# Second-layer attention of a two-layer vision tower: folded weights, transposed scores and one exponential per bank

## The edit

The query and key weights of a group are multiplied once into one 128x128 matrix (`aqk`), and the value and output weights into another (`mvo`); the biases ride along as a row of ones. The normalised rows are written by `centre` into a padded layout `xp`; their transpose is the key side (`kt`), and only a query side (`qt`) is projected. The scores are formed twice: in rows, four banks for four heads' positions, for the maximum alone, and then transposed, keys on the partitions, from a query side (`qm`) from which the maximum has been subtracted; the row of ones carries it, after `nmax` is transposed on TensorE. ScalarE takes four exponentials of 128x384 without bias and accumulation, and they are already in the layout that the value product needs, so the transposes of the probabilities and their copies go. The value product runs on the padded rows themselves, and row sums come from four matmuls with a matrix of ones. VectorE then takes the reciprocal of the sums over 128x384 (`divide`) and multiplies with it; GpSimd's multiplication over the probabilities goes. The tiles in PSUM share eight banks, with waits between their users (`bank[:, O]`, `SUM`, `X`, `Q` are the banks 0 to 3 of the row scores, `NEG` and `Y` the banks 4 and 5 of the transposed ones). The loops are written out instead of using `Fori`. The splitting of the last feed-forward's weights moves from the end of the phase to the middle of it, its subtractions to GpSimd. In the first feed-forward the attention weights arrive in 4 transfers that the host has padded, instead of 34, and the clearing of their tiles goes.

The core of the diff, with the new functions; the lines that it removes stand in the listing above.

```diff
@@ attention_phase, tiles @@
+        GL = GR * L
+        XBUF, KBUF = 5, 3
...
+        qm = sb("qm", [128, GR, L])
+        nmax = sb("nmax", [L, GR, ROWS, 32])
+        probs_t = [sb(f"probs_t{q}", [L, ROWS, GL]) for q in range(2)]
+        ones = sb("ones", [L, 32])
+        rinv = sb("rinv", [128, GR, L])
         ot = sb("ot", [128, GR, L])
...
+        aqk = sb("aqk", [128, GR, 128])
+        mvo = sb("mvo", [128, GR, D])
+        bank = psum("bank", [128, 8, BANK])
+        O, SUM, X, Q, NEG, Y = range(6)
+        def groups(b):
+            return bank[:, b, 0:GL].rearrange("m (g l) -> m g l", g=GR)
...
@@ gpsimd @@
...
+            for i in range(XBUF):
+                nc.gpsimd.memset(xp[i][:], 0.0).then_inc(set_up, 1)
+                pool.wait_ge(set_up, 2 * i + 1)
+                nc.gpsimd.memset(xp[i][:, :, :, ONE], 1.0).then_inc(set_up, 1)
+            nc.gpsimd.memset(ones[:], 1.0).then_inc(set_up, 1)
+            nc.gpsimd.memset(nmax[:], 0.0).then_inc(set_up, 1)
+            for k in range(B):
+                rstd_of(k)
+                if k == B // 2 + 6:
+                    pool.wait_ge(w1_hi, 1)
+                    nc.gpsimd.tensor_tensor(w1[:, 3, :], raw1[:, 0, :], f32(w1[:, 0, :]), ALU.subtract)
+                if k == B // 2 + 8:
+                    nc.gpsimd.tensor_tensor(w1[0:64, 4, :], raw1[0:64, 1, :], f32(w1[0:64, 1, :]), ALU.subtract)
+                if k == B // 2 + 12:
+                    pool.wait_ge(w2_hi, 1)
+                    nc.gpsimd.tensor_tensor(w2[:, :, 1, :], raw2[:], f32(w2[:, :, 0, :]), ALU.subtract)
@@ vector @@
+            def row_max(k):
+                dve.wait_ge(s_ready, k + 1)
+                for p in range(ROWS):
+                    nc.vector.tensor_reduce(nmax[:, :, p, ONE], groups(p), AX.X, ALU.max,
+                                            negate=True).then_inc(nmax_ready, 1)
+            def add_to_h(k):
+                dve.wait_ge(y_in_bank, k + 1)
+                nc.vector.tensor_tensor(h[:, k, :], bank[:, Y, 0:D], h[:, k, :], ALU.add).then_inc(h_added, 1)
+            def variance(k):
                 nc.vector.bn_stats(stats[:], h[:, k, :])
                 dve.drain()
...
+                nc.vector.bn_aggr(mv[:, k % 2], stats[:]).then_inc(aggr_step, 1)
                 dve.wait_ge(aggr_step, k + 1)
...
+                nc.vector.tensor_scalar(mv[:, k % 2, 1:2], mv[:, k % 2, 1:2], EPS_LN, None, ALU.add).then_inc(var_ready, 1)
+            def subtract_max(k):
+                dve.wait_ge(nmax_in_bank, k + 1)
+                nc.vector.tensor_tensor(qm[:], groups(NEG), qt[k % 2][:], ALU.add).then_inc(qm_ready, 1)
+            def divide(k):
+                dve.wait_ge(o_in_bank, k + 1)
+                nc.vector.reciprocal(rinv[:], groups(SUM)).then_inc(rinv_ready, 1)
+                dve.wait_ge(rinv_ready, k + 1)
+                nc.vector.tensor_tensor(ot[:], groups(O), rinv[:], ALU.mult).then_inc(ot_ready, 1)
+            def centre(k):
                 dve.wait_ge(rstd_ready, k + 1)
...
+                q = k % 2
+                nc.vector.tensor_scalar(xp[k % XBUF][:].rearrange("l g p d -> l (g p) d")[:, :, 0:HD],
+                                        h[:, k, :].rearrange("l (i d) -> l i d", i=H), mv[:, q, 0:1], rstd[:, q:q + 1],
+                                        ALU.subtract, ALU.mult).then_inc(xp_ready, 1)
+            for t in range(FIRST, LAST):
+                if 0 <= t + 1 < B:
+                    row_max(t + 1)
+                if t + 5 == STORED:
+                    dve.wait_ge(cls_stored, 16 * NCLS)
+                if 0 <= t + 5 < B:
+                    variance(t + 5)
+                if t == FIRST:
+                    dve.wait_ge(set_up, 2 * XBUF + 2)
+                if 0 <= t - 1 < B:
+                    divide(t - 1)
+                if 0 <= t + 4 < B:
+                    centre(t + 4)
+                if 0 <= t + 1 < B:
+                    subtract_max(t + 1)
+                if 0 <= t - 1 < B:
+                    add_to_h(t - 1)
@@ scalar @@
...
+            def take_kt(k):
+                act.wait_ge(x_in_bank, k + 1)
+                nc.scalar.activation(kt[k % KBUF][:], groups(X), ACT.Copy).then_inc(kt_ready, 1)
+            def take_qt(k):
+                act.wait_ge(q_in_bank, k + 1)
+                nc.scalar.activation(qt[k % 2][:], groups(Q), ACT.Copy).then_inc(qt_ready, 1)
+            def exps(k):
+                act.wait_ge(st_ready, k + 1)
+                for p in range(ROWS):
+                    nc.scalar.activation(probs_t[k % 2][:, p, :], bank[:, ROWS + p, 0:GL], ACT.Exp).then_inc(exp_ready, 1)
+            act.wait_ge(aqk_in_bank, 1)
+            nc.scalar.activation(aqk[:], bank[:, 0:GR, 0:128], ACT.Copy, scale=SCALE).then_inc(aqk_ready, 1)
+            act.wait_ge(mvo_in_bank, 1)
+            nc.scalar.activation(mvo[:], bank[:, ROWS:ROWS + GR, 0:D], ACT.Copy).then_inc(mvo_ready, 1)
+            for t in range(FIRST, LAST):
+                if 0 <= t < B:
+                    exps(t)
+                if 0 <= t + 3 < B:
+                    take_kt(t + 3)
+                if 0 <= t + 2 < B:
+                    take_qt(t + 2)
...
@@ tensor @@
+            def fold_weights():
                 for g in range(GR):
+                    ins = nc.tensor.matmul(bank[:, g, 0:128], att["wq"][:, g, :], att["wk"][:, g, :], start=True,
+                                           stop=True)
+                ins.then_inc(aqk_in_bank, 1)
+                for g in range(GR):
+                    ins = nc.tensor.matmul(bank[:, ROWS + g, 0:D], att["wv"][:, g, :], att["wo"][:, g, :], start=True,
+                                           stop=True)
+                ins.then_inc(mvo_in_bank, 1)
+            def scores(k):
+                pe.wait_ge(qt_ready, k + 1)
+                pe.wait_ge(kt_ready, min(k + 2, B))
+                if k >= 3:
+                    pe.wait_ge(ot_ready, k - 2)
                 for g in range(GR):
                     for p in range(ROWS):
+                        rows = slice(32 * p, 32 * p + 32)
+                        ins = nc.tensor.matmul(bank[:, p, L * g:L * g + L], qt[k % 2][rows, g, :],
+                                               kt[k % KBUF][rows, g, :], start=True, stop=True)
+                ins.then_inc(s_ready, 1)
+            def scores_t(k):
+                pe.wait_ge(qm_ready, k + 1)
+                if k >= 2:
+                    pe.wait_ge(h_added, k - 1)
+                if k > 0:
+                    pe.wait_ge(exp_ready, ROWS * k)
+                for g in range(GR):
+                    for p in range(ROWS):
+                        rows = slice(32 * p, 32 * p + 32)
+                        ins = nc.tensor.matmul(bank[:, ROWS + p, L * g:L * g + L], kt[k % KBUF][rows, g, :],
+                                               qm[rows, g, :], start=True, stop=True)
+                ins.then_inc(st_ready, 1)
+            def attend(k, scored):
+                pe.wait_ge(exp_ready, ROWS * (k + 1))
+                pe.wait_ge(nmax_ready, ROWS * (scored - 1) + 1)
+                for g in range(GR):
+                    for p in range(ROWS):
+                        nc.tensor.matmul(bank[32 * p:32 * p + 32, O, L * g:L * g + L], xp[k % XBUF][:, g, p, :],
+                                         probs_t[k % 2][:, p, L * g:L * g + L], start=True, stop=True)
+                pe.wait_ge(nmax_ready, ROWS * (scored - 1) + 2)
+                for p in range(ROWS):
+                    ins = nc.tensor.matmul(bank[32 * p:32 * p + 32, SUM, 0:GL], ones[:], probs_t[k % 2][:, p, :],
+                                           start=True, stop=True)
                 ins.then_inc(o_in_bank, 1)
 
+            def transpose_x(k, scored):
+                if k == 0:
+                    pe.wait_ge(aqk_ready, 1)
+                pe.wait_ge(xp_ready, k + 1)
+                if scored > 0:
+                    pe.wait_ge(nmax_ready, ROWS * (scored - 1) + 3)
+                if k > 0:
+                    pe.wait_ge(kt_ready, k)
                 for g in range(GR):
+                    ins = nc.tensor.transpose(groups(X)[:, g], xp[k % XBUF][:, g].rearrange("l p d -> l (p d)"), ident[:])
+                ins.then_inc(x_in_bank, 1)
+            def project_q(k, scored):
+                pe.wait_ge(kt_ready, k + 1)
+                if k > 0:
+                    pe.wait_ge(qt_ready, k)
+                if scored > 0:
+                    pe.wait_ge(nmax_ready, ROWS * scored)
+                for g in range(GR):
+                    ins = nc.tensor.matmul(groups(Q)[:, g], aqk[:, g, :], kt[k % KBUF][:, g, :], start=True, stop=True)
+                ins.then_inc(q_in_bank, 1)
+            def transpose_nmax(k, weighted):
+                pe.wait_ge(nmax_ready, ROWS * (k + 1))
+                if k == 0:
+                    pe.wait_ge(mvo_ready, 1)
+                if weighted > 0:
+                    pe.wait_ge(exp_ready, ROWS * (weighted - 1) + 1)
```

(172 more changed lines are left out.)

128 lines of the change are left out of this document (5 added, 123 removed).

## What the kernel has to compute

```python
def _L1_attn_ref(x, W_qkv, b_qkv, W_out, b_out):     # x: layer-normalised, 32 x 128 x 192
    HEAD, HD = 12, 16
    xh = x.reshape(b, n, h, hd)
    qkv = jnp.einsum('bnhd,hde->bnhe', xh, W_qkv) + b_qkv   # a 16 x 48 weight for each head
    q, k, v = jnp.split(qkv, 3, axis=-1)
    scores = jnp.einsum('bihd,bjhd->bhij', q, k) / jnp.asarray(f, x.dtype) ** 0.5
    p = jax.nn.softmax(scores, axis=-1)
    attn = jnp.einsum('bhij,bjhd->bihd', p, v)
    return attn.reshape(b, n, f) @ W_out + b_out
...
h = h + _L1_attn_ref(_layernorm(h, axis=-1), L1_attn_W_qkv, L1_attn_b_qkv, L1_attn_W_out, L1_attn_b_out)
```

## Where the time went without the edit

| | |
|---|---|
| median of 3 runs | 1191.52 us (1190.88 to 1193.19) |
| profiled execution | 1195.88 us, span of its trace 1193.9 us |
| TensorE busy / weight loads | 1111.1 us (93%) / 939.6 us (79%) |
| VectorE busy | 900.9 us (75%) |
| ScalarE busy | 675.1 us (57%) |
| GpSimd busy | 472.5 us (40%) |
| mean granted TensorE clock | 0.961 |

### One profiled run, no edit

The page is one execution under the profiler, slowest core; times in us unless marked ns, Lnnn a source line. Parts: engine busy times, 40 slices in busy tenths (PEclk is TensorE's granted clock), DMA queues, the critical chain, the costliest instruction groups (busy, mean ns, idle before and its releaser), DMA issues. The chain is left out here.

```text
span 1193.9 us, 21904 instructions
## 1 busy us (share of the span) xinstructions
PE 1111.1 (93%) x7640; PEld 939.6 (79%) x7640; DVE 900.9 (75%) x1680; ACT 675.1 (57%) x2368; POOL 472.5 (40%) x332
## 2 busy tenths in 40 slices
PE   2799999999999999999958999979999999969998
PEld 1477787787787777778648999878888888859998
DVE  6877878878878788776888995156788887648884
ACT  1465465455455455546525665145788888846664
POOL 2645655655555554354343221003444444411110
PEclk9899999999999999999988997796999999979999
DMA  8854355355345441000008000001000000000001
GB/s 208 210 103 91 72 103 99 69 99 105 70 90 107 79 81 27 1 1 1 1 4 210 10 0 0 1 5 61 1 0 0 0 0 0 1 1 21 26 26 33
DMA packets 26180, 60.21 MB, mean 50 GB/s; under 512 B 4307, under 2 KB 17350, under 8 KB 25734
## 3 DMA queue, kind: packets, MB, share of 16 engines
q0 software_dynamic: 7056, 38.54, 16.9%
q1 hardware_dynamic: 19062, 20.86, 6.9%
HBM read 55.94 MB, written 3.15 MB: 49 GB/s over the span
## 5 line engine op out<-in xcount | busy, mean ns | idle before, releaser
L498 ACT ACTIVATE probs<-s_ps,nmax 128x128 f32<-128x128 f32 x384 | 134.4, 372 | 141.1 <-DVE nmax L356 141.1
L598 PE MATMUL s_ps<-ys,xt 96*128 96x512 f32 x384 | 183.3, 599 | 0.0
L619 PE MATMUL ring<-w,xs 128*128 128x512 f32 (+1 forms) x640 | 164.9, 380 | 1.5 <-ACT probs_t L492 1.5
L1477 ACT ACTIVATE probs_a<-s_ps_a,nmax_a 128x128 f32<-128x128 f32 x384 | 136.0, 392 | 50.5 <-DVE nmax_a L1406 50.4
L1358 POOL TENSOR_TENSOR probs_a<-probs_a,rinv_a 128x768 f32<-128x768 f32 x64 | 94.0, 1469 | 127.1 <-DVE rinv_a L1418 127.1
L619 PEld LDWEIGHTS ring<-w,xs 128*128 128x128 f32 x640 | 115.7, 192 | 25.3 <-ACT probs_t L492 1.7
L245 POOL TENSOR_TENSOR rstd<-mv,nhalf 128x1 f32<-128x1 f32 x32 | 61.1, 1909 | 184.7 <-DVE mv L314 184.7
L1097 ACT ACTIVATE gf_f<-hid_ps_f,b 128x256 f32<-128x256 f32 x192 | 79.4, 464 | 92.8 <-PE hid_ps_f L1176 89.7
L625 PE MATMUL o_ps<-g,probs_t 128*128 128x192 f32 x768 | 130.2, 326 | 1.0 <-ACT probs_t L492 1.0
L598 PEld LDWEIGHTS s_ps<-ys,xt 96*128 96x128 f32 x384 | 73.9, 192 | 67.1 <-issue 63.0
L1174 PE MATMUL hid_ps_f<-xs_f,w 128*128 128x256 f32 x768 | 121.1, 290 | 5.4 <-DVE xs_f L942 5.4
(11 more groups left out here) (187 smaller groups left out, 2435.8 us busy)
## 6 DMA issues: line engine op xcount, KB each, us to landing
wte_acc<-in_wte POOLq DMA_DIRECT2D x49, 768.0 KB, 9.7
cls_a<-in_a SPq DMA_DIRECT2D x10, 576.0 KB, 12.0
out<-h SPq DMA_DIRECT2D x16, 192.0 KB, 2.0
x_pad<-in_x SPq DMA_DIRECT2D x2, 1152.0 KB, 26.4
raw<-in_ffn_w SPq DMA_DIRECT2D x4, 384.0 KB, 7.0
g<-in_w_o SPq DMA_DIRECT2D x1, 1152.0 KB, 9.4
g<-in_w_o SPq DMA_DIRECT2D x2, 576.0 KB, 12.9
probs<-in_w_o SPq DMA_DIRECT2D x1, 1152.0 KB, 18.4
```

The costliest lines, as they stand in the source:

```text
L498: ins = nc.scalar.activation(probs[:, q, i, :], s_ps[:, j, L * (i % HG):L * (i % HG) + L], ACT.Exp, bias=nmax[:, q, i:i + 1], accum_out=rs ...
L598: ins = nc.tensor.matmul(s_ps[:, j, :], xt[q][:, c, :], ys[:, c, HG * j:HG * j + HG, :].rearrange("p h l -> p (h l)"), start=False, stop=( ...
L619: nc.tensor.matmul(ring[b][:, 0:hi - lo], stack[i], w5[:, i, lo:hi], start=(i == 0), stop=False)
L1477: ins = nc.scalar.activation(probs[:, q, GR * p + g, :], s_ps[:, p, L * g:L * g + L], ACT.Exp, bias=nmax[:, q, p, g:g + 1], accum_out=rsum ...
```

## Expected

A second-attention round through VectorE and TensorE was to take 7.7 to 8.2 us against 7.3, adding 13 to 29 us over 32 images, less 5 us from fill and drain: 1205 us, range 1163 to 1240 us.

## On the chip

The edit cost 3.4% of the run time.

The kernel after takes 1232.62 us (1231.77 to 1233.80, 4 runs) against 1191.20 us before on the same chip: ratio 1.0345, 95% interval 1.0327 to 1.0363.

What follows compares the result with a forecast made beforehand.

Steps and rivals of the forecast that it cites:

- who binds, and the chain: Second attention: TensorE set the pace before; VectorE enters the path, next scores wait for the divided output behind the output projection.
- 7.3 us for an image: Second attention before the change: 42 reductions in 150 us, two an image, some 20.6 images, 7.3 us each.
- the round at the full clock: Second attention after the change: one image's chain of VectorE and TensorE work sums to 7.7 to 8.2 us.
- The reciprocal: VectorE's division in each round: 4.8 ns per further element from two small reciprocals, carried to 384, about 2.0 us.
- the projection, put at 0.95: Output projection on TensorE in each second-attention round: about 0.95 us exposed.
- maxima and statistics: VectorE in each round: four maxima of 384 elements, 2.0 us, and statistics, 0.8 us.
- the scores, put at up to 1.5: Scores on TensorE in each round: 1.0 to 1.5 us with four row groups at once.
- the 0.4 us of handoffs: Handoffs between engines in each second-attention round: 0.4 us.
- The sum of 13 to 29 us: Second attention: rounds 0.4 to 0.9 us above 7.3 us add 13 to 29 us over 32 images.
- a lower one: TensorE idles in each round, and a lower granted clock would add to the time; no size given.
- fill and drain: Start and end of the phase: weight splitting no longer delays the last feed-forward, giving back an estimated 5 us.
- The rival that the reciprocal is fast: Reciprocal at 384 elements takes 0.56 us, round about 6.5 us, time about 1165 us; chance of faster 0.35.

## Looking back

### Why the prediction was right about the round and wrong about the time

**The main cause.** The change made the second attention a serial round. TensorE forms the scores of an image; VectorE takes their maxima, works out statistics, and divides for an earlier image, 2.55 us for the reciprocal over 128x384 elements and 0.56 us for the multiplication; TensorE, which works in program order and is done with its other work by then, waits about 2 us for this in front of the output projection, and the next scores stand behind that projection. An image takes 7.97 and 9.09 us in turn, where TensorE, busy without a break, took 7.28 us before: about half of the loss is the longer round at the full clock, the other half the low clock. With only the projection moved one step later, the reciprocal and the banks as they were, the kernel took 1180.29 us instead of 1232.62, 1.1% under the kernel before. With the reciprocal replaced by a copy of the same size it took 1148.65 us. So it is the long division together with the place of the projection, and undoing either is enough. It is not the amount of TensorE's work, which with the copy is as large as ever and takes 5.96 us a round, nor that of VectorE's, which is the same with the projection moved.

**Right: who binds, and the chain.** The prediction said that TensorE set the pace before, that VectorE comes into the path, and that the next scores wait for the divided output and stand behind the output projection. That is the round that the trace shows. Its 7.3 us for an image before holds too (225.3 / 31 = 7.27), though the 42 reductions that it counted in 150 us are 21 images and not 20.6. Of the two links the projection is the one that counts: freed banks with the projection left in its place gave 1254.69 us, the cost of the copies that free them included; both undone gave 1169.98 us.

**Right in sum, wrong in its terms: the round at the full clock.** It put one round at 7.7 to 8.2 us; at the full clock it is 7.97. The reciprocal had been carried from 191 ns for 6 elements and 220 ns for 12 to about 2.0 us for 384, and took 2.55: (2553 - 220) / 372 = 6.3 ns for each further element, not 4.8. That made 0.55 us too little, some 18 us over 32 images, and the projection, put at 0.95, takes 1.18 us until the next scores. Other terms were too large by as much: maxima and statistics, put at 2.8 us, take 2.58; the scores, put at up to 1.5, hold the maxima back 1.01; of the 0.4 us of handoffs about 0.1 is left.

**The step that failed: the clock had no price.** The sum of 13 to 29 us went by the full clock throughout, and a lower one "would add to this" in a closing sentence. TensorE idles some 2 us in every round, and in every second one it then works 3.8 us at a granted clock of 0.55, mostly 1.2 GHz: 9.09 instead of 7.97 us. Filling the wait with useless matmuls kept the clock at 1.00 and the rounds at 7.96 us, and gave 20.7 us back with nothing taken away: half of the 41.4 us. The 1211.90 us that are left lie inside the 1199 to 1215 us that the prediction's sum gives for the kernel, its 5 us for fill and drain taken off; it is the low clock that took the kernel out of them. The Trainium skill, page "TensorE: Matmul & The Clock Gate", section "What's actually happening", tells of exactly these two levels and of a clock that goes by how busy the engine has been; the trace agrees, with 0.55 and 1.00 in turn.

**The rival that the reciprocal is fast.** The prediction gave a chance of 0.35 to a faster kernel, with a reciprocal of 0.56 us like the other operations of that width as the strongest way there. With a copy in its place, which is what that rival amounts to, the kernel took 1148.65 us; but the reciprocal is not fast. The two small reciprocals in the trace of before already spoke against it: each further element cost 4.8 ns, where the addition over 384 elements took 558 ns, at most 1.5 ns for one. By the Trainium skill, page "VectorE: DVE Perf Modes", section "The TRN2 errata — SBUF-src ops pay a fixed extra latency per instruction", an operation of 384 elements from PSUM is an estimated (120 + 384) / 0.96 = 525 ns; the measured reciprocal is nearly five times that, while the copy of the same elements took 550 ns. The same page, section "First, the fixed hardware budget", has the reciprocal as an iterated division, and that is the side on which the trace comes down.

**Fill and drain** were to give back 5 us, because the splitting of weights no longer delays the last feed-forward. The first image is done 2.9 us earlier, but what follows the last image takes 0.5 us longer, so 2.4 us came back. The last rounds are as serial as the others and run partly at the low clock: the last four take 7.67, 9.09, 9.02 and 7.46 us, where before they took 7.20, 7.48, 7.70 and 5.94.

**What is left open.** Moving the statistics behind the division, or taking fewer maxima, was not tried. At the full clock VectorE's reciprocal starts some 0.4 us after the end of the sums, and at the low clock 0.1 us, so an estimated 0.4 us a round is the most that it could give. Why the clock falls in every second round and not in each is not shown.

### What to carry to other kernels

When a change takes work off a full engine, look for the wait in its program order that ties it to the engine that gets new work: an operation that waits for a late result holds back everything behind it, and here moving that one operation a step later was worth 52 us, more than the change had cost. A price carried from two small shapes to a large one by what each further element costs can fall short and wants a margin: here 4.8 ns between 6 and 12 elements became 6.3 ns up to 384. When the engine that set the pace begins to wait in every round, price the round at the low clock as well as at the full one.

### What the runs showed of the hardware

- The reciprocal on VectorE costs 6.3 to 6.6 ns an element at this width (2553 ns for 384; the copy of the same tile took 550 ns), and it makes no difference whether it reads PSUM (2553 ns) or SBUF (2543 ns).
- Score matmuls that go round four row groups with 32 rows each ran at twice the rate of those that alternate between two groups with 16 rows: 24 instructions in 0.95 us after, where each half of before had 12 in 0.94 us (first a line of the timeline before, then one of after). Which of the two differences does it was not separated.

```profile
899.63 0.94 PE L1553 MATMUL s_ps_a<-kt_a,qt_a 16*128 16x128 f32 x12
```

```profile
949.13 0.95 PE L1470 MATMUL bank_a<-kt_a,qt_a 32*128 32x128 f32 x24
```

- The granted clock alternated from round to round, one round at 1.00 and the next beginning at 0.55, though the rounds have the same work and nearly the same waits (2.08 and 1.81 us) in them; in the kernel with the projection moved alone, where TensorE waits 1.06 us a round, it was 1.00 from 850 to 1000 us.
